# When the split of the next stage's output weight is done in a self-attention stage: two instructions between batches, or two places inside the score loop

## The chip, the cores and the metric

The kernel runs on one core of one Trainium2 chip. The metric is the device time of one execution in microseconds; the median of three runs stands for a kernel. One execution was also taken by the hardware profiler, and every row shown here comes from that one. Engine names in the rows: PE is TensorE's matmul, PEld its weight load, DVE is VectorE, ACT is ScalarE, POOL is GpSimd, SP is SyncE, which issues most transfers. L407 is line 407 of the kernel.

## What is computed

A decoder of two layers over x of 4 batches x 512 tokens x 512 features, all float32, with a layernorm after each of its six parts: a self-attention, a cross-attention and a mixture of experts in layer 0; a self-attention with rotary embedding, a cross-attention and a ternary feed-forward in layer 1. The change lies in the first part, `self_attention_0`:

```python
x = _layernorm(x + _L0_attn_ref(x, Wq, bq, Wk, bk, Wv, bv, Wo, bo))
# _L0_attn_ref: q, k, v = x @ W + b, each cut into 8 heads of 64 features;
# softmax(q k^T / sqrt(8)) v per head, over 512 keys; the heads side by side, @ Wo + bo
...
# layer 1's self-attention, later in the same program, ends in
return attn @ Wo        # Wo is 2048 x 512: the tensor L1_attn_Wo below
```

## The kernel before

The stages follow one another, each in a block of its own with a barrier behind it. `self_attention_0` is the first; it covers 0 to 482 us of the span. In it each engine runs its own instruction list in a loop over the 4 batches, and semaphores (named rings `sc`, `ta`, `tv`, `mm` of 4, 1, 1 and 2 PSUM banks) order the engines. One batch is worked like this:

- PE transposes `x_rows` (X0), then computes the 4 + 4 + 4 groups of q, k and v (`mm` ring). DVE adds the bias into `whole`; ACT rounds it into `high` and the `k_high`/`q_parts` tensors, DVE subtracts to get the low parts (`k_low`). `whole` and `high` are idle from here to the next batch.
- The score loop runs over steps i = 0 to 47, of which i = 0 to 31 (8 heads x 4 tiles of queries) have a score tile. At step i PE computes score tile i into a bank of `sc` (L252, L253), and transposes tile i - 4 of `probs`, the even tiles into bank `ta`, the odd ones into bank `tv` (L109). DVE takes the negated row maximum of tile i (L371), and at odd steps copies an odd transposed tile out of `tv` into a `turned` buffer (L380, four steps behind). ACT computes exp of tile i (L323, which also frees the score bank), and at even steps copies an even tile out of `ta` (L333, two steps behind). From i = 13 on PE also does the product with v at every other step (L275), and DVE copies `products` and writes `feats` once per group of 8 steps. A transpose into `tv` waits until DVE has copied the tile before out of the one bank (`tv.free`); the score matmul of tile i waits until exp of tile i - 4 is done (`sc.free`).
- The tail: PE transposes `feats`, ACT copies it (L336), PE multiplies by `wo` in 4 groups of 4 matmuls (L295), and DVE adds bias and residual, takes statistics and applies the layernorm to the 4 token tiles (L402 to L89). PE then goes straight on with the next batch's `x_rows`, which SP loaded (L214).

Beside its own work the stage prepares layer 1's output weight. `L1_attn_Wo` has 16 blocks of 128 x 512; each batch handles 4 of them, two at a time (u = 0, 1): a load of 512 KB, an ACT copy that rounds it to fp32r (the high part), a DVE subtraction that leaves the low part, and a store of 1 MB to `packed.wo1`, which is read far later. Before the change both loads of a batch are issued as soon as `whole` and `high` are idle, into these two; ACT's two copies (L339) follow its copies of `feats` at the very end of its batch, into the buffers `turned_0` and `turned_1`; DVE's two subtractions (L412) follow the statistics of token tiles 0 and 1 in the tail; and SP stores both at L207. Because the results lie in `turned` buffers, the first copies into them in the next batch wait for the stores (L330 and L377).

GpSimd, once the first batch's layernorm is done, issues 60 transfers (`pack_experts`) of together 10 MB from its own DMA queue; they copy expert weights from one place in HBM to another, in the background of batch 1. They are the queue q0 in the rows, and the transfers that SP issues are q1.

The names in the diff: `b` is the batch, `PARTS` is 8, `s.out_rows_in` counts loads landed, `s.out_high` ACT's copies, `s.out_low` DVE's subtractions, `s.out_stored` stores landed (16 ahead from the start).

Of the kernel before, what the change touches and what calls it, by code (L numbers as in the profile page):

```python
# [19 lines left out]
F32 = mybir.dt.float32  # L20
F32R = mybir.dt.float32r
# [3 lines left out]
ALU = mybir.AluOpType  # L25
AX = mybir.AxisListType

P = 128
B, S, D = 4, 512, 512
NT = S // P  # L30
# [38 lines left out]
class Ring:  # L69


    def __init__(self, sem, name, size=2):
        self.full, self.free, self.size = sem(f"{name}_full"), sem(f"{name}_free"), size


def tile_statistics(dve, st, j, rows):

    dve.bn_stats(st.stats[:, j, :], rows)  # L78
    dve.drain()
    dve.bn_aggr(st.mean_var[:, j, :], st.stats[:, j, :])  # L80
# [32 lines left out]
def blocks_of(bank, n):  # L113
    return bank[:, 0:n * P].rearrange("p (c t) -> p c t", c=n)
# [19 lines left out]
def self_attention_0(nc, m, x, Wq, bq, Wk, bk, Wv, bv, Wo, bo, packed, a):  # L134
# [14 lines left out]
    PACE = (0, 2, 4, 6)  # L149
    COPY_LAG, BACK_LAG, FEATS_LAG = 12, 14, 15  # L150
    TA_LAG, TV_LAG = 2, 4
    PARTS = 2 * KD
    X0, Q0, F0 = 0, NT, NT + TILES
    SC, TA, TV, MM = F0 + NT, TILES // 2, TILES // 2, 3 * KD + 2 * GROUPS + NT
    with ExitStack() as ctx:
        sb, sem = allocator(nc, ctx, "a0")
# [9 lines left out]

        turned = [sb(f"turned_{i}", [P, NT, S]) for i in range(TURNED - 2)] + [x_rows, x_cols]
        feats, feats_t = sb("feats", [P, NT, D]), x_cols
        out_rows = [whole[:], high[:].bitcast(F32)]
        out_parts = [part[:].rearrange("p (h l) n -> p h l n", h=2).bitcast(F32R) for part in turned[0:2]]  # L170
        st = norm_buffers(sb)
        sc, ta, tv, mm = m.banks[0:4], m.banks[4:5], m.banks[5:6], m.banks[6:8]
        s = Names()
# [9 lines left out]
        @block.sync  # L183
        def _(sp):

            sp.dma_start(x_rows[:], x[0].rearrange("(j p) d -> p j d", p=P)).then_inc(s.x_loaded, 16)
            sp.dma_start(wq[:], chunked(Wq)).then_inc(w_q, 16)
            sp.dma_start(bq_col[:], columns(bq), allow_slow_non_contiguous=True).then_inc(w_q, 16)
            sp.dma_start(bk_col[:], columns(bk), allow_slow_non_contiguous=True).then_inc(w_k, 16)
            sp.dma_start(wk[:], chunked(Wk)).then_inc(w_k, 16)  # L190
            sp.dma_start(wv[:], chunked(Wv)).then_inc(w_v, 16)
            sp.dma_start(bv_row[:], bv.partition_broadcast(P)).then_inc(w_v, 16)
            sp.dma_start(m.x_tok[:], x.rearrange("b (j p) d -> p (b j) d", p=P)).then_inc(x_tok_loaded, 16)
            sp.dma_start(wo[:], chunked(Wo)).then_inc(w_out, 16)
            sp.dma_start(bo_row[:], bo.partition_broadcast(P)).then_inc(w_out, 16)
            next_out = a["L1_attn_Wo"].rearrange("(g h p) n -> g p h n", h=2, p=P)

            def load_out(b):
                sp.wait_ge(s.high_done, b * PARTS + PARTS)
                sp.wait_ge(s.low_done, b * PARTS + PARTS)  # L200
                for u in range(2):
                    sp.dma_start(out_rows[u], next_out[bass.ds(b * 2 + u, 1)].rearrange("o p h n -> p (o h) n")).then_inc(s.out_rows_in, 16)

            def store_out(b):
                for u in range(2):
                    sp.wait_ge(s.out_low, b * 2 + u + 1)
                    sp.dma_start(packed.wo1[bass.ds(b * 4 + 2 * u, 2)].rearrange("h p l n -> p h l n"), out_parts[u].bitcast(F32)) \  # L207
                      .then_inc(s.out_stored, 16)

            with sp.Fori(1, B) as b:  # L210
                load_out(b - 1)
                sp.wait_ge(x_tok_loaded, 16)
                sp.wait_ge(s.mm.full, b * MM - NT)
                sp.dma_start(x_rows[:], m.x_tok[:, bass.ds(b * NT, NT), :]).then_inc(s.x_loaded, 16)  # L214
                store_out(b - 1)
            load_out(B - 1)
            store_out(B - 1)
            sp.wait_ge(s.out_stored, 2 * B * 16 + 16)

        @block.tensor  # L220
# [79 lines left out]
        def _(act):  # L300
            with act.Fori(0, B) as b:
# [13 lines left out]
                for i in range(TILES + TA_LAG):  # L315
# [10 lines left out]
                    if n >= 0 and n % 2 == 0:  # L326
                        h, j = divmod(n, NT)
                        act.wait_ge(s.ta.full, b * TA + n // 2 + 1)
                        if n == 0:
                            act.wait_ge(s.out_stored, b * 32 + 16)  # L330
                        if j == 0 and h >= TURNED:
                            act.wait_ge(s.mm.full, b * MM + 3 * KD + 2 * ((h - TURNED) // GROUP) + 1)
                        act.copy(turned[h % TURNED][:, :, j * P:(j + 1) * P], blocks_of(ta[0], NT)).then_inc(s.ta.free, 1)  # L333
                for j in range(NT):
                    act.wait_ge(s.sc.full, b * SC + F0 + j + 1)
                    act.copy(feats_t[:, :, j * P:(j + 1) * P], blocks_of(sc[j], KD)).then_inc(s.sc.free, 1)  # L336
                act.wait_ge(s.out_rows_in, b * 32 + 32)
                for u in range(2):
                    act.copy(out_parts[u][:, :, 0, :], out_rows[u]).then_inc(s.out_high, 1)  # L339

        @block.vector
        def _(dve):
            with dve.Fori(0, B) as b:
# [24 lines left out]
                for i in range(TILES + FEATS_LAG + 1):  # L368
# [4 lines left out]
                    if 0 <= n < TILES and n % 2 == 1:  # L373
                        h, j = divmod(n, NT)
                        dve.wait_ge(s.tv.full, b * TV + n // 2 + 1)
                        if n == 1:
                            dve.wait_ge(s.out_stored, b * 32 + 16)  # L377
                        if j == 1 and h >= TURNED:
                            dve.wait_ge(s.mm.full, b * MM + 3 * KD + 2 * ((h - TURNED) // GROUP) + 1)
                        dve.tensor_copy(turned[h % TURNED][:, :, j * P:(j + 1) * P], blocks_of(tv[0], NT)).then_inc(s.tv.free, 1)  # L380
                    g, at = divmod(i - COPY_LAG - (GT - 1), GT)
                    if at == 0 and 0 <= g < GROUPS:
                        n = 3 * KD + 2 * g
# [13 lines left out]
                first = 3 * KD + 2 * GROUPS  # L397
                dve.wait_ge(w_out, 32)
                dve.wait_ge(x_tok_loaded, 16)
                for j in range(NT):  # L400
                    x = m.x_tok[:, b * NT + j, :]
                    dve.tensor_tensor(x, x, bo_row[:], ALU.add)  # L402
                dve.drain()
                for j in range(NT):
                    x = m.x_tok[:, b * NT + j, :]
                    dve.wait_ge(s.mm.full, b * MM + first + j + 1)
                    dve.tensor_tensor(x, mm[(first + j) % 2], x, ALU.add).then_inc(s.mm.free, 1)  # L407
                    dve.drain()
                    tile_statistics(dve, st, j, x)
                    if j < 2:  # L410
                        dve.wait_ge(s.out_high, b * 2 + j + 1)
                        dve.tensor_tensor(out_parts[j][:, :, 1, :], out_rows[j], out_parts[j][:, :, 0, :].bitcast(F32), ALU.subtract) \  # L412
                           .then_inc(s.out_low, 1)
                layernorm(dve, st, b, m, s)

        @block.gpsimd
        def _(pool):
# [2452 lines left out]
```

## Time and profile before

| | us |
|---|---|
| median of 3 runs | 2920.96 |
| lowest and highest | 2916.5, 2926.72 |
| the profiled execution | 2926.72 |
| its span, first to last instruction | 2925.0 |
| PE busy in the span | 2687.7 (92%) |
| DVE busy | 1805.9 (62%) |
| ACT busy | 1409.8 (48%) |
| mean granted clock of TensorE | 0.970 of full speed |

The span is what the profile's rows divide; the execution's own time is 1.7 us more. A busy share is the time in which an engine had an instruction in it; PE's is modelled and rounds up, so that a wait of PE is better seen from the starts of its instructions. In a timeline row the first number is the start, the second how long the row's instructions lasted together, and the bracket at the end is the idle time of that engine just before, with what ended it. A row of stretches gives from and to, the length, the busy time (and instructions) of PE, PEld, DVE, ACT and POOL in this order, TensorE's granted clock (1.00 is full speed), the busy share of the DMA engines, and GB/s. A row of a DMA queue gives its packets, MB, and the time that they took as a share of 16 engines' stretch.

### The profile page before, as it was taken

What the parts mean: (1) busy time and instruction counts of PE and PEld (TensorE: products, weight loads), DVE (VectorE), ACT (ScalarE), POOL (GpSimd) and SP (SyncE); (2) the same over time, 40 slices, a digit from 0 to 9 for tenths busy, and PEclk for the clock granted to TensorE, in tenths of its full rate; (3) what the DMA queues carried; (4) which work ended last, traced back from release to release, by engine and by line L of the source; (5) the groups of instructions that cost most, each with busy time, mean ns of one, the idle gap of its engine ahead of it and who ended that gap; (6) DMA issues with size and microseconds to landing.
All of it is one profiled execution on the core that took longest, in us unless ns stands there. A gap on an engine that the chain in (4) does not pass through costs nothing. (4 is left out here: it accounts for less than half of the span.)

```text
span 2925.0 us, 40483 instructions
## 1 busy us (share of the span) xinstructions
PE 2687.7 (92%) x12665; PEld 1678.4 (57%) x12686; DVE 1805.9 (62%) x3459; ACT 1409.8 (48%) x2965; POOL 316.3 (11%) x405
## 2 busy tenths in 40 slices
PE   8999997978999986998998999996999999997887
PEld 4454554445588863776776777774545454533443
DVE  5665674654443336755755756753777777874676
ACT  4454452322133322553652652742577676764554
POOL 0230003000711113001001001002110101000000
PEclk9999998989999998999999999998999999998999
DMA  4393104741687754223233223211000000002000
GB/s 151 71 108 80 43 14 152 275 154 49 202 273 242 241 181 163 95 102 103 72 107 111 66 101 115 66 65 58 5 5 6 5 6 2 2 2 87 8 22 29
DMA packets 114166, 266.24 MB, mean 91 GB/s; under 512 B 14464, under 2 KB 37008, under 8 KB 113200
## 3 DMA queue, kind: packets, MB, share of 16 engines
q1 hardware_dynamic: 97152, 211.16, 21.9%
q0 software_dynamic: 16816, 52.64, 7.9%
q8 instruction: 100, 1.64, 0.2%
q14 instruction: 98, 0.80, 0.1%
HBM read 208.97 MB, written 58.48 MB: 91 GB/s over the span
## 5 line engine op out<-in xcount | busy, mean ns | idle before, releaser
L2451 DVE TENSOR_REDUCE x_neg_max<-bank 128x1 f32<-128x512 f32 x512 | 327.4, 684 | 95.9 <-PE bank L2296 95.4
L2403 ACT ACTIVATE x_weights<-bank 128x512 f32<-128x512 f32 x512 | 279.1, 600 | 127.0 <-PE bank L2307 122.1
L1826 ACT ACTIVATE a_probs<-bank,a_neg_max 128x128 f32<-128x128 f32 (+3 forms) x256 | 135.9, 531 | 241.7 <-DVE a_neg_max L1916 237.6
L1726 PE MATMUL bank<-a_x_high,a_weights 128*128 128x512 f32 x640 | 219.2, 406 | 9.2 <-DVE a_x_low L1848 4.5
L109 PEld LDWEIGHTS bank<-all_ident,a_probs 128*128 128x128 f32 x1200 | 151.4, 140 | 84.2 <-issue 44.7
L109 PE MATMUL bank<-all_ident,a_probs 128*128 128x128 f32 x1200 | 193.4, 273 | 2.2 <-ACT a_probs_t L1818 2.2
L1761 PE MATMUL bank<-a_k_cols,a_q_cols 128*128 128x128 f32 (+3 forms) x512 | 176.8, 434 | 0.3
L1818 ACT COPY a_probs_t<-bank 128x128 f32<-128x128 f32 (+3 forms) x256 | 107.4, 420 | 144.2 <-PE bank L109 144.0
L1790 PE MATMUL bank<-a_wo,a_att_high 128*128 128x512 f32 x512 | 162.3, 398 | 4.7 <-DVE a_q_cols L1865 2.9
L1451 DVE TENSOR_TENSOR moe_acc<-bank,moe_acc 128x512 f32 x79 | 54.6, 692 | 170.7 <-PE bank L1117 170.5
L1106 PE MATMUL bank<-moe_gh_cols,moe_item 128*128 128x256 f32 x632 | 151.9, 384 | 2.5 <-DMA moe_item<-moe_items 2.2
L1117 PE MATMUL bank<-moe_item,moe_wide 128*128 128x256 f32 x632 | 149.4, 379 | 0.0
L1773 PE MATMUL bank<-a_probs_t,a_v_rows 128*128 128x512 f32 (+3 forms) x512 | 148.6, 433 | 0.0
L1726 PEld LDWEIGHTS bank<-a_x_high,a_weights 128*128 128x128 f32 x640 | 121.8, 190 | 40.8 <-issue 9.4
L1205 ACT ACTIVATE moe_wide<-bank,moe_item 128x256 f32<-128x256 f32 x158 | 66.2, 470 | 162.1 <-PE bank L1106 135.5
L96 POOL TENSOR_TENSOR a_ln_rstd<-a_ln_var_eps,all_minus_half 128x4 f32<-128x4 f32 x8 | 8.2, 1020 | 1254.7 <-DVE a_ln_var_eps L1925 824.8
L1832 ACT ACTIVATE a_probs<-a_probs,a_inv_sum 128x128 f32<-128x128 f32 (+3 forms) x256 | 142.1, 555 | 2.7 <-DVE a_inv_sum L1921 2.7
L2296 PE MATMUL bank<-x_k_cols,x_q_cols 64*128 64x512 f32 x512 | 136.2, 498 | 3.5 <-DVE x_neg_max L2451 3.4
L1916 DVE TENSOR_REDUCE a_neg_max<-bank 128x1 f32<-128x128 f32 (+3 forms) x256 | 125.8, 491 | 19.8 <-issue 1.3
L2329 PE MATMUL bank<-x_weights,x_v_rows 128*17 128x512 f32 x1024 | 134.6, 598 | 0.0
L1106 PEld LDWEIGHTS bank<-moe_gh_cols,moe_item 128*128 128x128 f32 x632 | 118.2, 191 | 22.4 <-DMA moe_item<-moe_items 7.1
L2307 PE MATMUL bank<-x_q_cols,x_k_cols 64*128 64x512 f32 x512 | 127.5, 417 | 3.2 <-ACT x_weights L2403 2.8
(407 smaller groups left out, 5538.4 us busy)
## 6 DMA issues: line engine op xcount, KB each, us to landing
a_weights<-split_qkv SPq DMA_DIRECT2D x80, 512.0 KB, 3.6
moe_item<-moe_items SPq DMA_DIRECT2D x79, 257.0 KB, 3.6
moe_item<-moe_items SPq DMA_DIRECT2D x79, 256.0 KB, 3.5
a_wo<-split_out SPq DMA_DIRECT2D x8, 2048.0 KB, 7.9
a_wo<-split_out SPq DMA_DIRECT2D x16, 1024.0 KB, 10.2
split_qkv<-x_qkv_parts SPq DMA_DIRECT2D x12, 1024.0 KB, 5.6
moe_items<-in_L_ffn_e_w POOLq DMA_DIRECT2D x40, 256.0 KB
split_out<-a_turned SPq DMA_DIRECT2D x8, 1024.0 KB, 4.4
```

Source lines behind the costliest of these rows:

```text
L109: last = pe.transpose(bank[:, c * P:(c + 1) * P], rows[:, c * P:(c + 1) * P], ident)
L1106: last = pe.matmul(bank(("hidden", i))[:, c * TOKENS:(c + 1) * TOKENS], weight[:, k, c * P:(c + 1) * P], x_now[:, i % 2, k * TOKENS:(k + 1 ...
L1117: last = pe.matmul(bank(("item", i))[:, j * LATENT:(j + 1) * LATENT], hid[:, i % 2, c * TOKENS + j * P:c * TOKENS + (j + 1) * P], weight[: ...
L1726: last = pe.matmul(mm[g % 2], weight[:, k, :], x[:, k, :], start=n == 0, stop=n == 3 * KD - 1)
L1761: pe.matmul(sc[n % 4][:, 0:t], q_cols[:, h % 2, j * P:t], k_cols[:, h // GROUP, 0:t], start=True, stop=True).then_inc(s.sc.full, 1)
L1773: last = pe.matmul(mm[g % 2][:, c * P:], v_rows[:, c, kv * HD1:(kv + 1) * HD1], probs_t[:, n % 2, c, c * P:], start=c == 0, stop=c == NT - 1)
L1790: last = pe.matmul(mm[g % 2], att[:, at, j * P:(j + 1) * P], wo[:, at, part, :], start=h == first and att is att_high and part == 0, stop= ...
L1826: act.activation(probs[:, n % SLOTS, 0:t], sc[n % 4][:, 0:t], ACT.Exp, bias=neg_max[:, n:n + 1], accum_out=row_sum[:, n:n + 1]).then_inc(s ...
L1832: act.activation(probs[:, i % SLOTS, 0:t1], probs[:, i % SLOTS, 0:t1], ACT.Copy, scale=inv_sum[:, i:i + 1]).then_inc(s.probs_ready, 1)
L2296: pe.matmul(score_banks[slot % 3], q_cols[rows, u % 2, pair, j * P:(j + 1) * P], k_cols[rows, u % 2, pair, :], start=True, stop=True).then ...
L2403: act.activation(weights[:, chunk % 2, k, :], weight_banks[slot % 2], ACT.Exp).then_inc(s.weight.free, 1)
L2451: dve.tensor_reduce(neg_max[:, g % 2, j, h:h + 1], score_banks[slot % 3], AX.X, ALU.max, negate=True) \
```

## The change

Five edits in `self_attention_0`.

1. SP: `load_out` and `store_out` become one `split_out`: load u = 0 into `whole`, wait for DVE's subtraction, store it, load u = 1 into `whole` again, wait, store. It runs ahead of the load of the next batch's `x_rows`, where the stores came behind it before.
2. The split has a result buffer of its own, `out_parts`; `turned_0`, `turned_1` and `high` are no longer used for it, and there is one buffer where there were two.
3. ACT: the copy for u = 0 stands at step i = 6 of the score loop, that for u = 1 at step i = 20, each behind a wait for its load and for the store before it. The two copies at the end of the batch go.
4. DVE: the subtraction for u stands at step i = 7 and i = 21, behind a wait for ACT's copy. The two in the tail go.
5. The waits for `out_stored` ahead of the first copies into `turned` go. The tail is moved into a function `layernorm_tail` that does the same in the same order, with one more wait for a load that PE has long needed by then.

```diff
--- before.py
+++ after.py
@@ -73,6 +73,21 @@
         self.full, self.free, self.size = sem(f"{name}_full"), sem(f"{name}_free"), size
 
 
+def layernorm_tail(dve, st, b, row_bias, m, y_bank, mm_at, s):
+
+    if row_bias is not None:
+        dve.wait_ge(s.x_loaded, b * 16 + 16)
+        for j in range(NT):
+            dve.tensor_tensor(m.x_tok[:, b * NT + j, :], m.x_tok[:, b * NT + j, :], row_bias[:], ALU.add)
+        dve.drain()
+    for j in range(NT):
+        dve.wait_ge(s.mm.full, mm_at(j) + 1)
+        dve.tensor_tensor(m.x_tok[:, b * NT + j, :], y_bank(j), m.x_tok[:, b * NT + j, :], ALU.add).then_inc(s.mm.free, 1)
+        dve.drain()
+        tile_statistics(dve, st, j, m.x_tok[:, b * NT + j, :])
+    layernorm(dve, st, b, m, s)
+
+
 def tile_statistics(dve, st, j, rows):
 
     dve.bn_stats(st.stats[:, j, :], rows)
@@ -149,6 +164,7 @@
     PACE = (0, 2, 4, 6)
     COPY_LAG, BACK_LAG, FEATS_LAG = 12, 14, 15
     TA_LAG, TV_LAG = 2, 4
+    SPLIT_AT = (6, 20)
     PARTS = 2 * KD
     X0, Q0, F0 = 0, NT, NT + TILES
     SC, TA, TV, MM = F0 + NT, TILES // 2, TILES // 2, 3 * KD + 2 * GROUPS + NT
@@ -166,8 +182,7 @@
 
         turned = [sb(f"turned_{i}", [P, NT, S]) for i in range(TURNED - 2)] + [x_rows, x_cols]
         feats, feats_t = sb("feats", [P, NT, D]), x_cols
-        out_rows = [whole[:], high[:].bitcast(F32)]
-        out_parts = [part[:].rearrange("p (h l) n -> p h l n", h=2).bitcast(F32R) for part in turned[0:2]]
+        out_rows, out_parts = whole, sb("out_parts", [P, 2, 2, D], F32R)
         st = norm_buffers(sb)
         sc, ta, tv, mm = m.banks[0:4], m.banks[4:5], m.banks[5:6], m.banks[6:8]
         s = Names()
@@ -193,28 +208,23 @@
             sp.dma_start(m.x_tok[:], x.rearrange("b (j p) d -> p (b j) d", p=P)).then_inc(x_tok_loaded, 16)
             sp.dma_start(wo[:], chunked(Wo)).then_inc(w_out, 16)
             sp.dma_start(bo_row[:], bo.partition_broadcast(P)).then_inc(w_out, 16)
+            sp.wait_ge(x_tok_loaded, 16)
             next_out = a["L1_attn_Wo"].rearrange("(g h p) n -> g p h n", h=2, p=P)
 
-            def load_out(b):
+            def split_out(b):
                 sp.wait_ge(s.high_done, b * PARTS + PARTS)
                 sp.wait_ge(s.low_done, b * PARTS + PARTS)
                 for u in range(2):
-                    sp.dma_start(out_rows[u], next_out[bass.ds(b * 2 + u, 1)].rearrange("o p h n -> p (o h) n")).then_inc(s.out_rows_in, 16)
-
-            def store_out(b):
-                for u in range(2):
+                    sp.dma_start(out_rows[:], next_out[bass.ds(b * 2 + u, 1)].rearrange("o p h n -> p (o h) n")).then_inc(s.out_rows_in, 16)
                     sp.wait_ge(s.out_low, b * 2 + u + 1)
-                    sp.dma_start(packed.wo1[bass.ds(b * 4 + 2 * u, 2)].rearrange("h p l n -> p h l n"), out_parts[u].bitcast(F32)) \
+                    sp.dma_start(packed.wo1[bass.ds(b * 4 + 2 * u, 2)].rearrange("h p l n -> p h l n"), out_parts[:].bitcast(F32)) \
                       .then_inc(s.out_stored, 16)
 
             with sp.Fori(1, B) as b:
-                load_out(b - 1)
-                sp.wait_ge(x_tok_loaded, 16)
+                split_out(b - 1)
                 sp.wait_ge(s.mm.full, b * MM - NT)
                 sp.dma_start(x_rows[:], m.x_tok[:, bass.ds(b * NT, NT), :]).then_inc(s.x_loaded, 16)
-                store_out(b - 1)
-            load_out(B - 1)
-            store_out(B - 1)
+            split_out(B - 1)
             sp.wait_ge(s.out_stored, 2 * B * 16 + 16)
 
         @block.tensor
@@ -326,17 +336,17 @@
                     if n >= 0 and n % 2 == 0:
                         h, j = divmod(n, NT)
                         act.wait_ge(s.ta.full, b * TA + n // 2 + 1)
-                        if n == 0:
-                            act.wait_ge(s.out_stored, b * 32 + 16)
                         if j == 0 and h >= TURNED:
                             act.wait_ge(s.mm.full, b * MM + 3 * KD + 2 * ((h - TURNED) // GROUP) + 1)
                         act.copy(turned[h % TURNED][:, :, j * P:(j + 1) * P], blocks_of(ta[0], NT)).then_inc(s.ta.free, 1)
+                    if i in SPLIT_AT:
+                        u = SPLIT_AT.index(i)
+                        act.wait_ge(s.out_rows_in, b * 32 + u * 16 + 16)
+                        act.wait_ge(s.out_stored, b * 32 + u * 16 + 16)
+                        act.copy(out_parts[:, :, 0, :], out_rows[:]).then_inc(s.out_high, 1)
                 for j in range(NT):
                     act.wait_ge(s.sc.full, b * SC + F0 + j + 1)
                     act.copy(feats_t[:, :, j * P:(j + 1) * P], blocks_of(sc[j], KD)).then_inc(s.sc.free, 1)
-                act.wait_ge(s.out_rows_in, b * 32 + 32)
-                for u in range(2):
-                    act.copy(out_parts[u][:, :, 0, :], out_rows[u]).then_inc(s.out_high, 1)
 
         @block.vector
         def _(dve):
@@ -373,11 +383,13 @@
                     if 0 <= n < TILES and n % 2 == 1:
                         h, j = divmod(n, NT)
                         dve.wait_ge(s.tv.full, b * TV + n // 2 + 1)
-                        if n == 1:
-                            dve.wait_ge(s.out_stored, b * 32 + 16)
                         if j == 1 and h >= TURNED:
                             dve.wait_ge(s.mm.full, b * MM + 3 * KD + 2 * ((h - TURNED) // GROUP) + 1)
                         dve.tensor_copy(turned[h % TURNED][:, :, j * P:(j + 1) * P], blocks_of(tv[0], NT)).then_inc(s.tv.free, 1)
+                    if i - 1 in SPLIT_AT:
+                        u = SPLIT_AT.index(i - 1)
+                        dve.wait_ge(s.out_high, b * 2 + u + 1)
+                        dve.tensor_tensor(out_parts[:, :, 1, :], out_rows[:], out_parts[:, :, 0, :].bitcast(F32), ALU.subtract).then_inc(s.out_low, 1)
                     g, at = divmod(i - COPY_LAG - (GT - 1), GT)
                     if at == 0 and 0 <= g < GROUPS:
                         n = 3 * KD + 2 * g
@@ -397,21 +409,8 @@
                 first = 3 * KD + 2 * GROUPS
                 dve.wait_ge(w_out, 32)
                 dve.wait_ge(x_tok_loaded, 16)
-                for j in range(NT):
-                    x = m.x_tok[:, b * NT + j, :]
-                    dve.tensor_tensor(x, x, bo_row[:], ALU.add)
-                dve.drain()
-                for j in range(NT):
-                    x = m.x_tok[:, b * NT + j, :]
-                    dve.wait_ge(s.mm.full, b * MM + first + j + 1)
-                    dve.tensor_tensor(x, mm[(first + j) % 2], x, ALU.add).then_inc(s.mm.free, 1)
-                    dve.drain()
-                    tile_statistics(dve, st, j, x)
-                    if j < 2:
-                        dve.wait_ge(s.out_high, b * 2 + j + 1)
-                        dve.tensor_tensor(out_parts[j][:, :, 1, :], out_rows[j], out_parts[j][:, :, 0, :].bitcast(F32), ALU.subtract) \
-                           .then_inc(s.out_low, 1)
-                layernorm(dve, st, b, m, s)
+                layernorm_tail(dve, st, b, bo_row, m, lambda j: mm[(first + j) % 2],
+                               lambda j: b * MM + first + j, s)
 
         @block.gpsimd
         def _(pool):
```

## Rows read from the trace of the kernel before

**Rows 1.** The span of the core and its clock.

```profile
core 0: 2925.0 us, clock 0.970
```

**Rows 2.** Tail of batch 0 in the timeline: PE and DVE, around L412.

```profile
111.67 13.90 PE L295 MATMUL bank<-a_wo,a_x_cols 128*128 128x512 f32 x32
...
116.98 1.23 DVE L412 TENSOR_TENSOR a_turned<-a_whole,a_turned 128x1024 fp32r<-128x1024 f32 x1
118.75 0.69 DVE L407 TENSOR_TENSOR all_x_tok<-bank,all_x_tok 128x512 f32 x1 [0.54 <-PE bank L295]
```

**Rows 3.** End of the stage: the engines' last instructions at its barrier.

```profile
L155 SPq DRAIN  x1: 7/7/7, 473.8 to 473.8; - x1
L155 POOLq DRAIN  x1: 5905/5905/5905, 475.8 to 475.8; - x1
```

**Rows 4.** The split's own instructions: duration min/median/max in ns.

```profile
L339 ACT CAST a_turned<-a_whole x4: 1047/1048/1077, 112.5 to 459.9; 128x1024 fp32r<-128x1024 f32 x4
...
L412 DVE TENSOR_TENSOR a_turned<-a_whole,a_turned x4: 1225/1226/1228, 117.0 to 465.0; 128x1024 fp32r<-128x1024 f32 x4
```

**Rows 5.** Score loop of batch 1, timeline of ACT.

```profile
179.18 0.74 ACT L323 ACTIVATE a_probs<-bank,a_neg_max 128x512 f32<-128x512 f32 x1
...
179.86 0.74 ACT L323 ACTIVATE a_probs<-bank,a_neg_max 128x512 f32<-128x512 f32 x1
...
198.17 0.69 ACT L323 ACTIVATE a_probs<-bank,a_neg_max 128x512 f32<-128x512 f32 x1
```

**Rows 6.** Score loop of batch 1, timeline of DVE.

```profile
178.50 1.31 DVE L371 TENSOR_REDUCE a_neg_max<-bank 128x1 f32<-128x512 f32 x2
...
181.54 0.68 DVE L380 COPY a_turned<-bank 128x512 f32<-128x512 f32 x1
...
195.36 0.68 DVE L380 COPY a_x_cols<-bank 128x512 f32<-128x512 f32 x1
197.25 0.69 DVE L371 TENSOR_REDUCE a_neg_max<-bank 128x1 f32<-128x512 f32 x1 [1.21 <-PE bank L253]
...
199.33 0.68 DVE L380 COPY a_x_cols<-bank 128x512 f32<-128x512 f32 x1
```

**Rows 7.** Score loop of batch 1, timeline of PE.

```profile
182.54 0.60 PE L109 MATMUL bank<-all_ident,a_probs 128*128 128x128 f32 x4
...
200.96 0.60 PE L109 MATMUL bank<-all_ident,a_probs 128*128 128x128 f32 x4
```

**Rows 8.** Busy time in stretches; ends: granted clock, DMA share, GB/s.

```profile
177.00:180.00 3.00, 3.00 (x22) 2.52 (x21) 3.00 (x6) 3.00 (x10) 0.00 (x0) 1.00 0.94 100
189.00:192.00 3.00, 3.00 (x18) 1.76 (x16) 1.98 (x4) 1.93 (x6) 0.00 (x0) 1.00 0.95 164
222.00:225.00 3.00, 1.73 (x12) 1.49 (x13) 2.18 (x6) 0.38 (x1) 0.00 (x0) 0.94 0.95 118
225.00:228.00 3.00, 3.00 (x12) 2.42 (x11) 1.27 (x3) 2.40 (x5) 0.00 (x0) 0.50 0.93 115
```

**Rows 9.** SP's loads for the split (L202), issue to landing, batch 1, then batch 3.

```profile
DMA to landing us min/median/max: 28.1/33.2/38.2
...
DMA to landing us min/median/max: 3.4/3.8/4.3
```

**Rows 10.** SP's issues in batch 1, timeline.

```profile
163.80 0.40 SPq L202 DMA_DIRECT2D a_whole<-in_L_attn_Wo  x1
...
223.01 0.52 SPq L214 DMA_DIRECT2D a_x_rows<-all_x_tok  x1
```

**Rows 11.** DMA queues from 164 to 172 us, then from 184 to 188 us.

```profile
q0 software_dynamic: 288, 0.80, 103.2%
...
q0 software_dynamic: 138, 0.39, 63.9%
q1 hardware_dynamic: 135, 0.26, 43.3%
```

**Rows 12.** SP's load of x_rows in batch 1 (L214), issue to landing.

```profile
DMA to landing us min/median/max: 18.8/18.8/18.8
```

## The prediction

> **What bounds the kernel now.** I read the page's head first, for the share of each engine and the clock [rows 1], and then only the first stage, because the diff touches nothing else. Three places in it matter.
>
> The tail, where the old subtractions stand [rows 2]. PE works through 32 matmuls of L295 without a break, 13.90 us, so 3.4 us per token tile. DVE has add, statistics and the 1.23 us subtraction to do for one tile, and still waits 0.54 us for PE at the next. The tail runs at PE's pace, and the subtractions lie inside it.
>
> The end of the stage [rows 3]. SP, which waits for the last store, is through at 473.8; GpSimd's drain begins at 475.8 and ends at 481.7, and the next stage starts then. The store is 8 us from mattering.
>
> The score loop, where the work goes. It has two regimes [rows 8]. From step 4 to 12, before PE has products with v to do, DVE and ACT show no idle time (3.00 of 3.00 each). From step 13 on PE sets the pace: in 3.00 us DVE is busy for 1.98 and ACT for 1.93, and PE throughout. There PE has no spare time: what it loses, the stage loses. The three engines are tied through few buffers (four score banks, one `ta`, one `tv`).
>
> **Part by part.** Each split is one ACT copy, 1.05 us, and one DVE subtraction, 1.23 us [rows 4]; there are two per batch before and after. They are only moved, so I cost the leaving and the arriving.
>
> *Out of the tail: 0.* The cover is PE's 3.4 us per token tile. If that cover were absent, 8 subtractions of 1.23 us, 9.8 us, would be gained. ACT's old copies are its last work of the batch, while PE still has the 13.9 us of L295 before it. Gone are also the waits of the first `turned` copies for the stores; these landed before the next batch's loop began, so 0. Moving the load of `x_rows` behind the stores on SP costs 0, since both splits are over before the event that it waits for. The new buffer, the function and its extra wait cost 0: no instruction is issued more, and PE used that load long before.
>
> *First split, ACT at step 6, DVE at step 7, with the load in time.* In batch 1, ACT is through with step 6 and starts its next exp, tile 7, at 179.18 [rows 5]. The new copy goes in ahead of it: about 0.95 of its 1.05 us, as neighbours overlap by 0.1 (an exp of 0.74 us starts at 179.18 and the next at 179.86), so to 180.15. DVE is at 178.50 when it comes to its new wait [rows 6]. It stands still until 180.2, then subtracts, until 181.4: 2.9 us late, more than its own 1.23, because it waits for ACT with its row maxima 8 and 9 queued behind. Exp of tile 8, at 179.86 before, then cannot start before 182.1. DVE's copy of transposed tile 7, 181.54 before, moves by 2.9 too and ends at about 185.0. PE's transpose of tile 9 at 182.54 [rows 7] needs it; it had 0.4 us to spare. PE is 2.5 us late when its own regime begins. Lower bound: ACT's 0.95 alone, if DVE could catch up; it has no idle time there. Upper bound 2.9. I take 2.5.
>
> *Second split, steps 20 and 21.* ACT reaches exp 21 at 198.17; the new copy goes in ahead and runs to 199.1 [rows 5]. DVE is further on: its copy of step 21 ends at 196.0, and it then waits for ACT, and subtracts until 200.35. Row maximum 22 moves from 197.25 to 200.35, and the copy of tile 19 from 199.33 by 3.1 us [rows 6]. PE's transpose of tile 21 at 200.96 [rows 7] needs that copy's end, which was at 200.0: 1.0 us of slack, so PE loses 2.1 us. Lower bound 0 (if DVE's idle 1.0 us in each 3 us repays it in time), upper 3.1. I take 2.1, close to a plain count of the chain. Together 4.6 us per batch, 18.4 us in four.
>
> *The load in batch 1.* The first load is issued at the old place, 163.80 [rows 10]. In batch 3 it lands in 3.4 to 4.3 us, in batch 1 the two took 28.1 and 38.2 us [rows 9], as GpSimd's 10 MB of background transfers fill the DMA engines; from 164 to 172 us not one packet of SP's queue moved [rows 11]. Before the change nobody needed it until the tail. Now ACT waits for it at 179.2, and behind ACT's wait are queued all exps, so PE and DVE stop as well. It lands at 163.8 + 28.1 = 191.9: 12.7 us lost. All of batch 1 moves with batch 0's delay, and so do the transfers, which start behind batch 0's layernorm; the distance stays. Lower bound 0 (a landing by 179), upper 22.8, if it landed as the later of the two did (163.8 + 38.2 less 179.2).
>
> *The second load in batch 1.* The store is issued behind the subtraction, at 194.5, and the load right behind it. `x_rows`, also 1 MB and in the same traffic, took 18.8 us [rows 12], so the store lands at 213.3; 512 KB more took 38.2 - 28.1 = 10.1 us [rows 9], so the load lands at 223.4. ACT comes to step 20 at 198.17 + 12.7 + 2.5 = 213.4. Wait: 10.0 us. Lower bound 0, if the traffic has thinned; upper: the first 1 MB of the two loads took 38.8 us from the first issue, and 38.8 + 10.1 from 194.5 is 243.4, a wait of 30. I take 10.0, since `x_rows` is the one row of the same size in this traffic.
>
> The Trainium skill, DMA: Bandwidth & Descriptors, section "Queues, rings and completion order", says that each DMA engine takes turns between the queues that have work, one packet at a time. By that rule SP's first load would not wait for the backlog at all. Rows 11 speak against it for the first 8 us and for it from 184 us on, when both queues move 138 and 135 packets. By the rule the sum would be that of the second case below; by the row it is the forecast.
>
> *The clock.* Behind short waits of PE the granted clock fell in batch 1: 1.73 us of 3.00 busy in 222 to 225, then 0.50 for 3 us [rows 8], the lower level, 1.2 of 2.4 GHz. That is 1.5 us, with its edges 1.7. The change adds 8 places at which PE stands 2 us or more. Bounds 0 and 8 x 1.7 = 13.6; I take the half, 6.8, as these rows show one fall and not how often such a wait brings one.
>
> Sum: 18.4 + 12.7 + 10.0 + 6.8 = 47.9 us. The profiled execution took 2926.72 (span 2925.0 and 1.7 around it), which gives 2974.6. It was the slowest of the three; against the median of 2920.96 it is 2968.9, and I give 2969.
>
> **The rivals.**
>
> *Case 2: the first load is not late.* It was never needed early, and with one load in the queue, not two, it may pass quickly: 256 rows of 2 KB over 16 engines are 16 packets each, at 0.46 us for a packet of the other queue (1.032 x 16 x 8 / 288) and 0.21 for its own (0.433 x 16 x 4 / 135), in turn 10.7 us, in time for 179.2. The second load still comes late by 10 us (all of it starts 12.7 us earlier). 47.9 - 12.7 = 35.2: 2956. Against it: the 8 us without a packet.
>
> *Case 3: neither load is late.* 18.4 + 6.8 = 25.2: 2946. Against it: `x_rows` took 18.8 us even at 223.
>
> *Case 4: heavier.* The second load takes the upper bound, and the clock falls at every stall: 18.4 + 12.7 + 30 + 13.6 = 74.7: 2996. For it: 1 MB took 38 us in the same batch.
>
> *Case 5: the splits are absorbed.* PE turns out not to need DVE's late copies, as the buffers between them hold more than I count; only ACT's 0.95 at step 6 remains in four batches, 3.8 us, with the first load in time: 2925. Against it: one bank `tv`, and a busy share of 3.00 of 3.00.
>
> *Case 6: faster.* The tail is DVE-bound after all, in that the group of matmuls is held by its two banks: then up to 9.8 us leave it, and the kernel takes 2911 if the loop absorbs everything. It decides if PE's 3.4 us per token tile were under DVE's 2.9; it is not, by 0.54 us of DVE's idle time.
>
> **How the numbers follow.** Forecast 0.58, own range 2955 to 2985; case 2 0.15; case 3 0.08; case 4 0.10; case 5 0.06; case 6 0.03. A change of 0.3% is 8.8 us, about what a measurement of this kernel tells from none. Slower is the forecast and cases 2 to 4, 0.91; same is case 5, 0.06; faster is case 6, 0.03. The range runs from case 3, less the second split's lower bound in three or so of the batches, 2940, to case 4, 2996, and leaves some 0.15 outside.
>
> **What would show it.** In batches 0, 2 and 3: DVE idle ahead of the subtraction at step 7 for about 1.7 us, released by ACT's copy, and for 3.2 us at step 21; PE waiting for a DVE copy into `turned` at tiles 9 and 21. The stage's batches 0, 2 and 3 longer by 4 to 6 us. In batch 1: ACT idle for some 13 us ahead of the copy at step 6 and 10 us ahead of that at step 20, both released by SP's load, and that batch longer by 27 us or more. The tail as long as before, and everything behind the stage shifted only. I am wrong if the load of batch 1 lands in a few us, if PE shows no new wait, or if the store and load cost differ much from 18.8 and 10.1 us.

## The result: 1.8% slower

| us | before | after |
|---|---|---|
| median | 2921.83 (4 runs, 2916.5 to 2926.72) | 2975.14 (4 runs, 2962.41 to 2977.46) |
| profiled execution's span | 2925.0 | 2967.1 |
| start of the next stage in it | 481.91 | 534.25 |

The ratio is 1.0181, 95% interval 1.0158 to 1.0203, so 53 us by the medians. The first stage of the profiled execution became 52.3 us longer. Its span grew by 42 us only: layer 1's self-attention and cross-attention, which the diff does not touch, took 8.4 and 3.6 us less in this execution than in that of before, and the mixture of experts 1.8 us more. Thirteen executions of the changed kernel lie between 2962 and 2982 us, and the medians show no such gain. The stage is what there is to explain.

The page's head; PE did the work of before in it (2687.7 us there), in a longer span:

```profile
span 2967.1 us, 40490 instructions
...
PE 2685.1 (90%) x12665; PEld 1674.2 (56%) x12686; DVE 1800.7 (61%) x3459; ACT 1412.3 (48%) x2965; POOL 317.6 (11%) x405
```

To find where the stage grew I read two starts per batch from PE's timeline: of the first score matmul and of the first matmul with `wo`. The first length is the score loop, the second the tail and the next batch's projections. These are the two starts of batch 1, before and then after:

```profile
171.07 0.80 PE L252 MATMUL bank<-a_k_high,a_q_parts 128*128 128x512 f32 x1
...
226.74 13.71 PE L295 MATMUL bank<-a_wo,a_x_cols 128*128 128x512 f32 x30
```

```profile
175.59 0.80 PE L262 MATMUL bank<-a_k_high,a_q_parts 128*128 128x512 f32 x1
...
268.88 1.45 PE L305 MATMUL bank<-a_wo,a_x_cols 128*128 128x512 f32 x3
```

All of them, in us:

```
                      batch 0   batch 1   batch 2   batch 3
score loop, before      54.65     55.67     56.18     55.81
score loop, after       61.12     93.29     61.40     62.51
tail to next, before    59.40     60.90     59.53
tail to next, after     59.72     59.38     59.38
```

The loops grew by 56.0 us, 37.6 of it in batch 1. The tails, which lost their two subtractions, kept their length.

**The undisturbed batch.** ACT, DVE and PE in batch 0, to be held against [rows 5], [rows 6] and [rows 7] (those are of batch 1, whose first score matmul was at 171.07; here it is at 54.75, so a time here answers to one 116.3 us later there):

```profile
62.79 1.10 ACT L346 CAST a_out_parts<-a_whole 128x1024 fp32r<-128x1024 f32 x1
63.74 0.74 ACT L333 ACTIVATE a_probs<-bank,a_neg_max 128x512 f32<-128x512 f32 x1
...
65.78 0.69 ACT L333 ACTIVATE a_probs<-bank,a_neg_max 128x512 f32<-128x512 f32 x1 [1.21 <-DVE a_neg_max L381]
```

```profile
61.58 0.68 DVE L388 COPY a_turned<-bank 128x512 f32<-128x512 f32 x1
63.92 1.23 DVE L392 TENSOR_TENSOR a_out_parts<-a_whole,a_out_parts 128x1024 fp32r<-128x1024 f32 x1 [1.66 <-ACT a_out_parts L346]
65.07 1.28 DVE L381 TENSOR_REDUCE a_neg_max<-bank 128x1 f32<-128x512 f32 x2
...
81.75 0.68 DVE L388 COPY a_x_cols<-bank 128x512 f32<-128x512 f32 x1
85.65 1.22 DVE L392 TENSOR_TENSOR a_out_parts<-a_whole,a_out_parts 128x1024 fp32r<-128x1024 f32 x1 [3.22 <-ACT a_out_parts L346]
...
88.87 0.68 DVE L388 COPY a_x_cols<-bank 128x512 f32<-128x512 f32 x1
```

```profile
64.62 0.50 PE L262 MATMUL bank<-a_k_high,a_q_parts 128*128 128x512 f32 x1 [0.54 <-ACT a_probs L333]
...
67.09 0.63 PE L124 MATMUL bank<-all_ident,a_probs 128*128 128x128 f32 x4 [1.73 <-DVE a_turned L388]
...
89.70 0.63 PE L124 MATMUL bank<-all_ident,a_probs 128*128 128x128 f32 x4 [2.17 <-DVE a_x_cols L388]
```

ACT's copy takes its 0.95 us; DVE stands 1.66 us for it and then subtracts; exp of tile 8 waits 1.21 us for its maximum, which is queued behind DVE's wait. PE waits 0.54 us for an exp to free a score bank, and then 1.73 us for DVE's copy of a transposed tile. At step 21 the same happens with 3.22 us, and PE waits 2.17 us. No wait is for a transfer.

**Batch 1.** All waits of the two new instructions over the stage (total, times, longest), and ACT's two copies in batch 1:

```profile
DVE a_out_parts L392 <- ACT a_out_parts L346: 49.8, 8, 18.9
...
ACT a_out_parts L346 <- DMA a_whole<-in_L_attn_Wo: 30.2, 2, 15.6
```

```profile
198.33 1.04 ACT L346 CAST a_out_parts<-a_whole 128x1024 fp32r<-128x1024 f32 x1 [14.54 <-DMA a_whole<-in_L_attn_Wo]
...
237.05 1.04 ACT L346 CAST a_out_parts<-a_whole 128x1024 fp32r<-128x1024 f32 x1 [15.62 <-DMA a_whole<-in_L_attn_Wo]
```

SP's issues in batch 1 and, in the same order, how long each was under way (load, store, load, store):

```profile
168.33 0.40 SPq L218 DMA_DIRECT2D a_whole<-in_L_attn_Wo  x1
200.81 0.40 SPq L220 DMA_DIRECT2D split_out<-a_out_parts  x1
201.40 0.91 SPq L218 DMA_DIRECT2D a_whole<-in_L_attn_Wo  x1
239.53 0.39 SPq L220 DMA_DIRECT2D split_out<-a_out_parts  x1
```

```profile
DMA to landing us min/median/max: 30.0/30.0/30.0
...
DMA to landing us min/median/max: 28.4/28.4/28.4
...
DMA to landing us min/median/max: 35.6/35.6/35.6
...
DMA to landing us min/median/max: 13.5/13.5/13.5
```

The first load, issued at the place it always had, is 30.0 us under way, and now ACT waits 14.54 us for it. The second load is 35.6 us under way, behind the store, and ACT waits 15.62 us.

**The tail and the end.** DVE at the second token tile, and the barrier:

```profile
123.27 0.69 DVE L85 TENSOR_TENSOR all_x_tok<-bank,all_x_tok 128x512 f32 x1 [1.70 <-PE bank L305]
```

```profile
L171 SPq DRAIN  x1: 7/7/7, 486.9 to 486.9; - x1
...
L171 POOLq DRAIN  x1: 5905/5905/5905, 528.1 to 528.1; - x1
```

Where DVE waited 0.54 us for PE with a subtraction ahead [rows 2], it now waits 1.70: the time went into the wait. GpSimd's drain still ends last, long after SP's [rows 3].

### The profile page after: what moved, and what is told of

It reads as the page before. It is cut to its first block and busy times, and to the rows that moved or that the text cites. A ratio compares the mean times of both kernels' runs of the same rounds, so it can differ in the third digit from the quotient of the medians.

```text
span 2967.1 us, 40490 instructions
## 1 busy us (share of the span) xinstructions
PE 2685.1 (90%) x12665; PEld 1674.2 (56%) x12686; DVE 1800.7 (61%) x3459; ACT 1412.3 (48%) x2965; POOL 317.6 (11%) x405
## 5 line engine op out<-in xcount | busy, mean ns | idle before, releaser
L1915 DVE TENSOR_REDUCE a_neg_max<-bank 128x1 f32<-128x128 f32 (+3 forms) x256 | 125.6, 491 | 18.8
```

## Experiments

Each was timed beside the kernel before on the same chip. The loop lengths come from its profile, as above.

### e1_tail_empty

```diff
-                for u in range(2):
-                    act.copy(out_parts[u][:, :, 0, :], out_rows[u]).then_inc(s.out_high, 1)
+                act.sem_inc(s.out_high, 2)
...
-                        dve.tensor_tensor(out_parts[j][:, :, 1, :], out_rows[j], ..., ALU.subtract) \
-                           .then_inc(s.out_low, 1)
+                        dve.sem_inc(s.out_low, 1)
```

> This is the kernel before with ACT's 8 copies and DVE's 8 subtractions of the split left out; loads, stores and all waits stay (the stores write other data, so the output weight of layer 1 is not the split one). My theory: they lay under PE's matmuls and cost 0, so the time is that of the kernel before within 0.3% (some 9 us), and the start of the output matmuls (L295) and of the next batch do not move. Rival, the tail is bound by VectorE: up to 9.8 us faster, 2912.

2923.92 us beside 2922.64, ratio 0.9997 (0.9979 to 1.0015). Loops 54.68, 54.67, 54.70, 55.44; tails 59.38, 67.40, 59.38. The split cost nothing where it stood, and there is nothing to gain by moving it. The one long tail has another cause. PE's wait there, and a stretch behind it with the granted clock in the third column from the end:

```profile
PE bank L109 <- DMA a_x_rows<-all_x_tok: 4.0, 1, 4.0
```

```profile
244.00:247.00 3.00, 2.14 (x7) 1.27 (x6) 0.00 (x0) 1.26 (x3) 0.00 (x0) 0.50 0.11 45
```

The load of `x_rows` for batch 2 goes through the background traffic too. In the kernel before it came 0.6 us late; here PE was ready for it some 4 us sooner, it was 20.5 us under way, PE waited 4.0 us, and the clock was at its lower level from the end of that wait until 250.

### e2_both_loads_early

```diff
-        out_rows, out_parts = whole, sb("out_parts", [P, 2, 2, D], F32R)
+        out_rows, out_parts = [whole[:], high[:].bitcast(F32)], sb("out_parts", [P, 2, 2, D], F32R)
...
                 for u in range(2):
-                    sp.dma_start(out_rows[:], ...)
+                    sp.dma_start(out_rows[u], ...)
+                for u in range(2):
                     sp.wait_ge(s.out_low, b * 2 + u + 1)
...
-                        act.wait_ge(s.out_rows_in, b * 32 + u * 16 + 16)
+                        act.wait_ge(s.out_rows_in, b * 32 + 32)
```

> The changed kernel, but both loads of a batch are issued at once into whole and high, as before the change; ACT and DVE keep their new places. My theory: in batch 1 only the first wait for a load is left (14.5 us in the changed kernel), as the second load lands about 10 us behind the first (198 + 10 = 208) and ACT comes to step 20 at about 217; the second wait of 15.6 us goes, and with it the half clock behind it (some 4 us). But the store of the first half, 28.4 us under way in the changed kernel, must have landed too: 200.8 + 28.4 = 229 leaves a wait of 12 us, put down to the store. So with the store as the limit 2.5 to 5 us faster than the changed kernel, with the load alone 20 us faster.

2977.58 us, ratio 1.0192 (1.0168 to 1.0217); loops 61.10, 93.85, 62.90, 61.44: no better. ACT in batch 1:

```profile
205.23 1.04 ACT L347 CAST a_out_parts<-a_whole 128x1024 fp32r<-128x1024 f32 x1 [21.53 <-DMA a_high<-in_L_attn_Wo]
...
237.96 1.04 ACT L347 CAST a_out_parts<-a_high 128x1024 fp32r<-128x1024 f32 x1 [8.06 <-DMA split_out<-a_out_parts]
```

I had overlooked that this edit's first wait asks for both loads; so it became 21.5 us, until the second, 36.3 us under way, had landed, and the second wait shrank to 8.06 us and is now for the store. Their sum is 29.6 us, as in the changed kernel (30.2). It does not tell the loads apart as it was meant to, but it shows the store as the next in line.

### e3_background_last

```diff
-            layernorm_rstd(pool, st, 0, m, s)
-            pack_experts(pool, packed, a)
-            with pool.Fori(1, B) as b:
+            with pool.Fori(0, B) as b:
                 layernorm_rstd(pool, st, b, m, s)
+            pack_experts(pool, packed, a)
```

> The changed kernel, but GpSimd issues its 60 background transfers behind the last batch of the stage instead of behind the first. My theory: both waits for loads in batch 1 vanish (14.5 + 15.6 us), with them the falls of the clock around them (about 5 us), so batch 1 becomes as long as batch 2 and the stage ends about 35 us sooner than in the changed kernel, 17 to 22 us later than before the change. What the transfers then cost the next stage is not known; the stage's end is read from the profile. Rival, the loads are late for SP's own reasons: batch 1 keeps its waits.

Loops 61.39, 61.33, 62.52, 62.95. ACT waits for no load at all, batch 1 is like the others, and the stage's last layernorm comes 30 us sooner than in the changed kernel, where 35 was expected. The first load of batch 1, issued at 168.42, lands in 3.4 us: the lateness is the background traffic's. The kernel as a whole takes 3054.29 us, ratio 1.0447 (1.0428 to 1.0467). The waits of DVE for ACT's copy (eight of 3.2 us or less), and GpSimd's drain at the end of the stage:

```profile
DVE a_out_parts L392 <- ACT a_out_parts L346: 19.5, 8, 3.2
```

```profile
L171 POOLq DRAIN  x1: 82997/82997/82997, 531.8 to 531.8; - x1
```

GpSimd's drain lasts 83.0 us with the transfers just issued, 5.9 without [rows 3], and the barrier waits for it; the next stage begins at 615. The last packets of GpSimd's queue moved between 609.5 and 610, and the drain ended 5 us later, at 614.8: it lasted as long as the transfers did.

### e4_dve_three_later

```diff
-                    if i - 1 in SPLIT_AT:
-                        u = SPLIT_AT.index(i - 1)
+                    if i - 4 in SPLIT_AT:
+                        u = SPLIT_AT.index(i - 4)
```

> The changed kernel with DVE's subtraction three steps later (steps 10 and 24 in place of 7 and 21); ACT as changed. My theory: DVE no longer stands 1.66 and 3.22 us for ACT's copy, so the loss per undisturbed batch falls from 5.1 us to about 2 (ACT's 0.95 or DVE's 1.14 in the early regime, next to nothing in the late one), 12 us less over the four batches: about 2963. Rival, the loss is the added work itself and not the wait: no more than 3 us less in all.

2953.33 us, ratio 1.0101 (1.0081 to 1.012), 22 us under the changed kernel where I had expected 12. Loops 55.66, 92.86, 55.66, 56.62. Waits for the loads and for ACT's copy:

```profile
ACT a_out_parts L346 <- DMA a_whole<-in_L_attn_Wo: 30.7, 2, 17.7
...
DVE a_out_parts L392 <- ACT a_out_parts L346: 28.4, 2, 16.1
```

DVE waits in batch 1 only. The undisturbed batch loses 1.01 us instead of 5.1: four fifths of its loss was DVE's standing still, with the maxima and the `tv` copies queued behind, and not the work. The loops are 17.5 us shorter in all: 4.1 in each of the three undisturbed batches, and most of the rest from falls of the clock that are gone. Batch 1 gained next to nothing, as it waits for its loads instead.

### e5_loads_ahead

The first load has a buffer of its own and is issued a batch ahead; the second goes into `whole` and is split in place.

```diff
+        out_rows = [sb("out_rows", [P, 2, D]), whole]
+        out_parts = sb("out_parts", [P, 2, 2, D], F32R)
+        out_high, out_low = [out_parts[:, :, 0, :], high[:]], [out_parts[:, :, 1, :], whole[:].bitcast(F32R)]
...
+                load_out(b, 1)
+                sp.wait_ge(s.out_low, b * 2 + 1)
+                sp.dma_start(packed.wo1[bass.ds(b * 4, 2)]..., out_parts[:].bitcast(F32)).then_inc(s.out_stored[0], 16)
+                if ahead:
+                    load_out(b + 1, 0)
+                sp.wait_ge(s.out_low, b * 2 + 2)
+                for l, part in enumerate((high[:].bitcast(F32), whole[:])):
+                    sp.dma_start(packed.wo1[bass.ds(b * 4 + 2, 2)][:, :, l, :]..., part).then_inc(s.out_stored[1], 16)
```

> The changed kernel, all steps as changed (ACT 6 and 20, DVE 7 and 21), but no load or store of the split can be late: the first load goes into a buffer of its own and is issued a batch ahead, the second into whole as soon as it is idle, and the second half is split in place in whole and high, so that step 20 waits for no store. My theory: ACT's waits in batch 1 (14.5 and 15.6 us) and the half clock behind them go; what is left is the 5.1 us of each of the four batches and single falls of the clock at 1.7 us: 20 to 27 us over the kernel before, 2943 to 2950. Rival, the background traffic slows batch 1 by itself: more than 30 us over.

2941.70 us beside 2919.48, ratio 1.0072 (1.0049 to 1.0095), 21 us by the ratio and so within what was expected. Loops 60.87, 62.89, 59.79, 61.36: batch 1 is normal with the background traffic in place. DVE's waits for ACT's copies, of the second split and of the first:

```profile
DVE a_whole L407 <- ACT a_high L359: 12.9, 4, 3.2
...
DVE a_out_parts L407 <- ACT a_out_parts L359: 6.6, 4, 1.7
```

3.2 and 1.65 us each, as in the changed kernel. The loop of batch 2, in which the granted clock never fell, is 5.14 us over before's 54.65; that is the pure price of the two couplings. The other three, with one or two falls of the clock, are 1.1 to 3.1 us above it.

### e6_ahead_dve_later

```diff
 on e5_loads_ahead:
-                    if i - 1 in SPLIT_AT:
+                    if i - 4 in SPLIT_AT:
```

> As e5_loads_ahead, with DVE's subtractions at steps 10 and 24. The undisturbed batches of e4_dve_three_later lost 1.0 us each, so 4 us in four and little from the clock: 2924 to 2931, same as before within 0.3%.

2921.92 us, ratio 1.0006 (0.9994 to 1.0018). Loops 55.62, 55.65, 57.24, 55.63. The medians differ by 2.4 us, where 4 and little more was expected: the kernel before is reached again within 0.3%.

### e7_ahead_late_places

```diff
 on e6_ahead_dve_later:
-    SPLIT_AT = (6, 20)
+    SPLIT_AT = (14, 24)
```

> As e6_ahead_dve_later, with ACT's copies at steps 14 and 24 and DVE's subtractions at 18 and 28, all where PE sets the pace. ACT has 1.07 us of idle time in each 3.0 us there and DVE 1.0, so nothing is lost: the time of the kernel before, ratio 0.998 to 1.002. If something were gained over it, by the tail that is now empty, the ratio would be under 0.998; e1_tail_empty says no.

2914.50 us beside 2919.48, ratio 0.9984 (0.9970 to 0.9998), over 12 runs. Loops 54.67, 56.07, 55.70, 54.65. ACT around its first copy in batch 0:

```profile
73.76 0.59 ACT L353 COPY a_x_rows<-bank 128x512 f32<-128x512 f32 x1 [1.07 <-PE bank L124]
74.24 1.05 ACT L359 CAST a_out_parts<-a_out_rows 128x1024 fp32r<-128x1024 f32 x1
75.18 0.69 ACT L345 ACTIVATE a_probs<-bank,a_neg_max 128x512 f32<-128x512 f32 x1
...
76.76 0.59 ACT L353 COPY a_x_rows<-bank 128x512 f32<-128x512 f32 x1
```

The copy, 1.05 us, fits before the next exp, and the wait for PE of 1.07 us ahead of the next `ta` copy is gone instead: in this regime both engines do the split for nothing. The interval lies below 1 by a hair; two undisturbed loops equal before's 54.65, nothing in the profile explains a gain, and I do not claim one.

### e8_late_places_alone

```diff
 on the changed kernel:
-    SPLIT_AT = (6, 20)
+    SPLIT_AT = (14, 24)
...
-                    if i - 1 in SPLIT_AT:
+                    if i - 4 in SPLIT_AT:
```

> The changed kernel with its single buffers and its loads as changed, ACT at steps 14 and 24, DVE at 18 and 28. Undisturbed batches lose nothing. In batch 1 the first load lands some 30 us after 165, at 195, and ACT comes to step 14 at about 186: a wait of 9; the second load is issued behind DVE's step 18, at about 203, and lands 35 us later, at 238, while ACT comes to step 24 at about 212: a wait of 26. So 35 us and the clock remain, 35 to 42 us over before: places alone do not cure it, since the chain load, split, store, load has about 65 us of transfers in it and the loop lasts 50.

2946.20 us, ratio 1.0076 (1.0048 to 1.0104). Loops 54.70, 81.64, 55.69, 54.67. ACT in batch 1:

```profile
189.22 1.04 ACT L346 CAST a_out_parts<-a_whole 128x1024 fp32r<-128x1024 f32 x1 [2.36 <-DMA a_whole<-in_L_attn_Wo]
...
227.41 1.04 ACT L346 CAST a_out_parts<-a_whole 128x1024 fp32r<-128x1024 f32 x1 [23.11 <-DMA a_whole<-in_L_attn_Wo]
```

The kernel is 27 us over before by the medians, not 35 to 42, and there are 25.5 us of waiting, not 35: the first load was issued at 161.83 and under way for 27.4 us, and ACT had come to step 14 only at 186.9. The second was under way for 35.1 us, so the chain load, split, store, load is the larger part of the trouble in batch 1, here as in the changed kernel (15.6 of 30.2 us).

## Why the prediction was right

2969 was forecast and 2975 measured; the range held it. The total is closer than its terms: the splits and the two loads came out 9.5 us too small together, while the clock was 2.8 too large and the first loop began 2.3 us sooner by chance. By its steps, for the stage of the profiled execution (52.3 us):

| step | predicted | measured |
|---|---|---|
| work out of the tail | 0 | 0 (59.40 and 59.38; e1_tail_empty) |
| first split, undisturbed | 2.5 | 2.7 |
| second split, undisturbed | 2.1 | 2.4 |
| both, four batches | 18.4 | 20.5 (4 x 5.1) |
| first load of batch 1 | 12.7 | 14.5 |
| second load of batch 1 | 10.0 | 15.6 |
| clock | 6.8 | 4.0 |
| start of the first loop | 0 | -2.3 |

The two splits are read from PE's transposes, each counted from the first score matmul: tile 9 went from 11.47 to 14.18 us behind it, tile 21 from 29.89 to 34.95. The clock's row is what remains of the loops (56.0 - 20.5 - 30.2) with the tails' change (-1.3), and so a remainder and not a reading. The last row is of the execution and not of the change: the first score matmul began at 57.02 before, 54.75 after, 54.92 in e1_tail_empty and 57.37 in e6_ahead_dve_later.

*The mechanism of the undisturbed split* held as told: DVE's standing wait is 1.66 and 3.22 us (1.7 and 3.2 were forecast), and PE is caught through the single `tv` bank. In one detail it did not: PE waited at the transpose of tile 7, not of tile 9, and 0.54 us before that for a score bank, as exp of tile 7 stands behind ACT's copy. The transpose of tile 7 needs DVE's copy of tile 5, which is already behind the subtraction. The delay was carried on, and the 2.5 only came out 0.2 too small. e4_dve_three_later and e5_loads_ahead show that DVE's wait makes four fifths of the 5.1 us. The new buffer and the function cost nothing, as forecast: e7_ahead_late_places keeps them and takes 0.9984 of the time before.

*The first load* was 30.0 us under way, 28.1 in [rows 9]. Case 2, by which a single load would pass quickly, has fallen: it was the only one of SP's queue.

*The second load is the term that was mis-sized.* I had put the store at 18.8 and the load at 10.1 more. The store took 28.4, and the load landed 7.8 us behind it: 36.2 us from the store's issue, where I had 28.9. ACT, too, came to step 20 some 3.5 us later than forecast (at 221.4), which took up a part. Packets of the background queue in 200 to 208 us, where SP's has no row, and of both in 216 to 224:

```profile
q0 software_dynamic: 314, 0.86, 104.6%
...
q1 hardware_dynamic: 220, 0.75, 62.5%
q0 software_dynamic: 209, 0.56, 36.3%
```

For 8 us behind the issue nothing of the store moves, just as for the first load in [rows 11]. Turn-taking packet by packet, the rule of the Trainium skill that the prediction weighed (DMA: Bandwidth & Descriptors, "Queues, rings and completion order"), does not describe these stretches; it fits once both queues move, as the 220 and 209 packets in 8 us do. My 18.8 was a row of a later moment. Over the kernels, a transfer issued between 162 and 208 us, with nothing else of SP's on its way, took 24.5 to 30.7 us, with no trend in that stretch: 30.0 at 168 and 28.4 at 201 in the changed kernel, 30.2 at 208 in e2_both_loads_early. It was sooner only towards the end of the traffic, whose last packet in the changed kernel moved before 249: 20.5 at 221 (e1_tail_empty), 18.8 at 223 [rows 12], 13.5 at 240, and 4.5 at 266 with the traffic gone. Nor is it the kind of transfer: stores alone took 28.4 at 201, 30.2 at 208 and 9.4 at 230 (e8_late_places_alone). What was issued at 201 had to be costed by the early row, 28.1.

*The clock.* It was over-estimated, for a reason that the rows show:

```profile
189.00:192.00 3.00, 0.00 (x0) 0.00 (x0) 0.00 (x0) 0.00 (x0) 0.00 (x0) 0.50 1.04 122
202.00:205.00 3.00, 2.43 (x10) 2.16 (x11) 2.76 (x5) 1.87 (x6) 0.00 (x0) 0.50 0.94 107
206.00:209.00 3.00, 3.00 (x18) 1.75 (x17) 1.98 (x4) 1.90 (x6) 0.00 (x0) 1.00 1.04 115
242.00:245.00 3.00, 2.83 (x8) 1.01 (x8) 1.91 (x4) 1.02 (x4) 0.00 (x0) 0.50 0.79 111
```

It falls to 0.50 while PE stands for the load, which costs nothing, and stays there until 205 and until 246. PE's first matmuls behind the waits are at 200.1 and 238.8, so some 5 and 7 us of its work ran at the lower level. Of the six undisturbed splits only one (batch 3, at 461) brought a fall, for about 3 us, where I had put half of them. One trace is a small sample: with the same two couplings, 2 of 6 such splits brought a fall in e2_both_loads_early, 4 of 8 in e3_background_last and 2 of 8 in e5_loads_ahead. The falls at the ends of the score loops were three before (batches 1 to 3) and are three after (batches 0, 2 and 3); so batch 0's loop grew by 6.5 us where its splits cost 5.1.

The cases on the other side had nothing: e1_tail_empty excludes the DVE-bound tail, and the absorbed split exists, but only with DVE decoupled and the loads ahead (e6_ahead_dve_later, e7_ahead_late_places).

**What stays open.** Why SP's transfers, issued before 208 us in this traffic, do not move at all for 8 us or more, while those issued from 223 us on move their first packets within 2 us; no run varied the background transfers' size or packets.

## What to carry to other kernels

Work moved out of a place costs what it costs where it lands, so read first whether it cost anything where it stood: here DVE waited for PE right behind it. In a loop where three engines share single buffers, an instruction that waits for another engine costs its wait and everything queued behind it; putting the consumer three steps later made 5.1 us into 1.0 per batch, and putting both where another engine sets the pace made it 0. And a load that nobody waits for may be 30 us late unseen: before a wait is put near it, look at its landing in every iteration, not at the median, and issue it an iteration ahead.

## What the runs showed of the hardware

A DMA issued from SP between 162 and 208 us, while GpSimd's queue worked through its backlog of 256 KB transfers and nothing else of SP's was on its way, moved its first packet only 8 to 12 us later. It took 24.5 to 30.7 us for 512 KB or 1 MB, which take 3.3 to 5.0 us alone; a second one right behind it landed 33 to 38 us after its issue. GpSimd's drain at a block's end took 83.0 us right behind its 60 issues, until 5 us after their last packet (e3_background_last), and 5.9 us otherwise. A 4.0 us wait of PE in e1_tail_empty was followed by TensorE's lower clock from 241 to 250 us, and the tail was 8.0 us longer, half of it the wait.
